# Node stage of a graph-attention and slot kernel: logits in two column halves with the slots stationary, dispatch weights scaled by ScalarE

**Trace summary.** How to read it: one execution, slowest core, us unless ns; L and a number is a source line. 1 busy time by engine, 2 the same in 40 slices (tenths; PEclk the granted TensorE clock), 3 DMA queues, 4 the chain that set the end, 5 groups by cost and what they waited for, 6 DMA issues and landing times.

```text
span 1201.6 us, 26420 instructions
## 1 busy us (share of the span) xinstructions
PE 931.3 (78%) x7622; PEld 747.0 (62%) x7635; DVE 876.2 (73%) x1949; ACT 622.8 (52%) x1563; POOL 465.4 (39%) x791
## 2 busy tenths in 40 slices
PE   2888888256677667745999999999999966768766
PEld 1888888234445444435888888888888745434433
DVE  5777877166787767734999999999999866365545
ACT  1666666246666656604676666666766613112211
POOL 2232233476667666004554445445445431000000
PEclk9999999767877977857999999999999976978889
DMA  3899999467888888587666656665555459999999
GB/s 119 279 328 325 330 339 329 152 198 260 282 273 273 273 261 246 213 321 245 212 216 198 200 188 194 193 192 189 182 183 186 137 217 398 400 372 374 414 414 384
DMA packets 124487, 315.12 MB, mean 262 GB/s; under 512 B 26124, under 2 KB 27640, under 8 KB 124442
## 3 DMA queue, kind: packets, MB, share of 16 engines
q1 hardware_dynamic: 90922, 241.37, 55.8%
q0 software_dynamic: 15488, 51.24, 15.4%
q10 hardware_dynamic: 18032, 21.93, 5.1%
HBM read 202.80 MB, written 126.49 MB: 274 GB/s over the span
## 4 chain that ended last, share of the span: by engine, by line
DVE 32%; PE 20%; DMA 19%; issue 16%; ACT 3%; POOL 3%; DVEq 2%; ACTq 2%; SPq 1%; POOLq 0%
DMA xg<-node_rows,ix_s 8%; DVE gat L1509 6%; DVE x L1512 6%; DMA xa<-x 5%; PE ps L1006 4%; DMA out<-xo 3%; DVE bnn L1514 3%; PE ps L823 3%; PE ps L989 2%; DVE uu L1526 2%; PE ps L764 2%; DVE bnn L1515 2%; PE ps L774 2%; PE ps L974 2%; POOL xg L618 2%
## 5 line engine op out<-in xcount | busy, mean ns | idle before, releaser
L823 PE MATMUL ps<-vv,same 128*128 128x512 f32 x160 | 111.0, 783 | 55.4 <-DVE same L1365 28.9
L914 PE MATMUL ps<-wres,hnT 128*128 128x128 f32 x948 | 120.6, 277 | 2.0 <-ACT hnT L1026 1.8
L764 PE MATMUL ps<-wfc,haT 128*128 128x132 f32 x948 | 121.3, 278 | 0.5 <-ACT table L1026 0.4
L1619 DVE TENSOR_TENSOR xo<-ps,xo 128x768 f32<-128x768 f32 x79 | 75.5, 957 | 57.8 <-PE ps L1006 51.1
L877 PE MATMUL ps<-slT,uT 128*128 128x64 f32 x948 | 114.8, 271 | 0.9 <-ACT uT L1026 0.9
L914 PEld LDWEIGHTS ps<-wres,hnT 128*128 128x128 f32 x948 | 113.3, 194 | 3.4 <-ACT hnT L1026 2.4
L655 POOL DMA_INDIRECT agg<-seg_rows,ixn x80 | 86.9, 1086 | 71.7 <-POOL ixn L652 67.9
L764 PEld LDWEIGHTS ps<-wfc,haT 128*128 128x128 f32 x948 | 113.6, 191 | 1.3 <-issue 0.9
L877 PEld LDWEIGHTS ps<-slT,uT 128*128 128x128 f32 x948 | 112.1, 192 | 1.3 <-ACT uT L1026 1.3
L1026 ACT ACTIVATE haT<-ps 128x768 f32<-128x768 f32 x79 | 64.1, 811 | 78.9 <-PE ps L774 78.8
L618 POOL DMA_INDIRECT xg<-node_rows,ix_s x80 | 85.3, 1066 | 45.0 <-issue 24.6
(11 more groups left out here) (243 smaller groups left out, 2163.9 us busy)
## 6 DMA issues: line engine op xcount, KB each, us to landing
wr<-w SPq DMA_DIRECT2D x32, 1152.0 KB, 14.7
seg_rows<-zo SPq DMA_DIRECT2D x80, 396.0 KB, 4.3
node_rows<-frow SPq DMA_DIRECT2D x78, 396.0 KB, 3.8
xn<-x SPq DMA_DIRECT2D x79, 384.0 KB, 3.4
xa<-x SPq DMA_DIRECT2D x78, 384.0 KB, 4.5
x_dram<-x SPq DMA_DIRECT2D x78, 384.0 KB, 2.5
out<-xo SPq DMA_DIRECT2D x78, 384.0 KB, 11.7
xo<-x_dram ACTq DMA_DIRECT2D x54, 384.0 KB, 12.3
```

Of the source, the lines that this page charges most:

```text
L764: last = mm(bank(4 + 2 * b + c // 3, FC, c % 3 * FC), haT[:, b, c * P:(c + 1) * P], wfc[:, c, :], start=True, stop=True)
L823: mm(bank(2 * b), same[:, j, :], vv[:, j, 0:512], start=True, stop=True)
L914: last = mm(bank(3, P, c * P), hnT[:, c * P:(c + 1) * P], wres[:, :], start=True, stop=True)
```

**Starting point.**

| what | value |
|---|---|
| median of 3 runs | 1204.3 us (1199.35 to 1204.32) |
| profiled execution | 1203.34 us, its span 1201.6 us |
| busy over the span: PE, PEld | 931.3 us (78%), 747.0 us (62%) |
| busy over the span: DVE, ACT, POOL | 876.2 (73%), 622.8 (52%), 465.4 us (39%) |
| 720 to 780 us, in the node stage: PE, DVE, ACT busy of 60 us | 58.24, 55.80, 40.97 |
| granted TensorE clock in 720 to 780 us | 1.00 |

**Task.**

```python
# x: 10000 x 768.  First a graph attention over 10000 edges, then a slot layer.
x = x + gnn(layernorm(x), W_fc, attn_l, attn_r, W_res, src, dst)       # relu(res + agg)
xn = rms_norm(layernorm(x), norm_weight)
tok = l2_normalize(xn)
sl = l2_normalize(slots) * scale[:, None]                 # 64 slots x 768
logits = jnp.einsum('sd,btd->bst', sl, tok)               # <- multiplied in another way
dispatch_w = jax.nn.softmax(logits, axis=-1)              # over the 10000 nodes
combine_w = jax.nn.softmax(logits, axis=-2)               # over the 64 slots
y = jnp.einsum('btd,bst->bsd', xn, dispatch_w)            # weights scaled per node <- by another engine
y = gelu(einsum('sio,bsi->bso', fc1, y) + b1)
y = einsum('sio,bsi->bso', fc2, y) + b2
x = x + jnp.einsum('bsd,bst->btd', y, combine_w)
```

**Patch.** The logits of a tile were six accumulating products with the tile's transposed columns stationary and the slots moving. Now the slots are stationary (64 columns) and the tile moves (128 columns); the even work is split in two: columns 0 to 2 of the six accumulate in PSUM rows 0 to 63, columns 3 to 5 in rows 64 to 127. ScalarE copies that 128 x 128 result to `slg`, and one more matmul, with `slg` stationary against two stacked identities `pair`, adds the halves and turns them to nodes by slots. The logits use one bank where they used two. `group_weights` moves from one VectorE instruction for three tiles to three ScalarE instructions.

```diff
+        pair = sb("pair", [P, S])
+        slg = scratch("slg", [P, P])
...
-            def slot_logits(st, par):
+            def half_logits(st):
+                pe.wait_ge(n_ev3, st.t + 1)
+                if st.after(1):
+                    pe.wait_ge(n_sl, st.t)
+                for i in range(C // 2):
+                    for half in range(2):
+                        c = half * (C // 2) + i
+                        last = mm(ps[half * S:(half + 1) * S, HALVES * 512:HALVES * 512 + P], slT[:, c, :],
+                                  uT[:, c * P:(c + 1) * P], start=(i == 0), stop=(i == C // 2 - 1))
+                last.then_inc(n_lg, 1)
+
+            def slot_logits(st):
                 k = st.slot % NG
-                pe.wait_ge(n_ev3, st.t + 1)
-                if k == 0 and st.after(6):
-                    pe.wait_ge(n_L, st.div(3) - 1)
-                for c in range(C):
-                    last = mm(bank(LOGITS[par], S, k * S), uT[:, c * P:(c + 1) * P], slT[:, c, :], start=(c == 0), stop=(c == C - 1))
-                last.then_inc(n_lg, 1)
+                pe.wait_ge(n_sl, st.t + 1)
+                if k == 0 and st.after(3):
+                    pe.wait_ge(n_L, st.div(3))
+                mm(bank(LOGITS, S, k * S), slg[:, :], pair[:, :], start=True, stop=True).then_inc(n_ls, 1)
...  (TensorE, node_step)
                 if st.after(2):
-                    back = st.shift(-2)
-                    slot_logits(back, back.slot // NG % 2)
+                    half_logits(st.shift(-2))
                 if k == 0 and st.after(6):
                     group_inputs(st.div(3) - 2, NG, P, st.slot)
                 if st.after(1):
                     pe.wait_ge(n_ev1, st.t + (1 if tail else 2))
                     u_transposes(st.shift(-1))
+                if st.after(2):
+                    slot_logits(st.shift(-2))
                 if not tail:
                     x_products(st.shift(1))
...  (ScalarE)
+            def group_weights(q, par, tiles, rows):
+                act.wait_ge(g_back, q + 1)
+                act.wait_ge(n_gam, q + 1)
+                for j in range(tiles):
+                    last = nc.scalar.activation(pg[0:rows, j, :], ps[0:rows, 6 * 512 + j * S:6 * 512 + (j + 1) * S],
+                                                ACT.Copy, scale=gam[0:rows, par, j:j + 1])
+                last.then_inc(g_pg, 1)
+            def halves(st):
+                act.wait_ge(n_lg, st.t + 1)
+                if st.after(1):
+                    act.wait_ge(n_ls, st.t)
+                copy(slg[:, :], bank(HALVES, P)).then_inc(n_sl, 1)
...  (ScalarE, node_step)
                     ev1(st.shift(1))
+                if st.after(2):
+                    halves(st.shift(-2))
+                if not (isinstance(st.t, int) and st.t == FULL):
                     hh(st.shift(2))
...
                     square(back, back.slot // NG % 2)
+                if st.slot % NG == 2 and st.after(5):
+                    group_weights(st.div(3) - 1, (st.slot // NG + 1) % 2, NG, P)
...  (VectorE)
-                dve.wait_ge(n_lg, q * NG + tiles)
+                dve.wait_ge(n_ls, q * NG + tiles)
...
-            def group_weights(q, par, tiles, rows):
-                dve.wait_ge(g_back, q + 1)
-                dve.wait_ge(n_gam, q + 1)
-                v.tensor_tensor(pg[0:rows, 0:tiles, :],
-                                ps[0:rows, 6 * 512:6 * 512 + tiles * S].rearrange("p (k s) -> p k s", s=S),
-                                gam[0:rows, par, 0:tiles].unsqueeze(2).broadcast_to([rows, tiles, S]), ALU.mult)\
-                    .then_inc(g_pg, 1)
...  (VectorE, node_step)
-                if k == 2 and st.after(5):
-                    group_weights(st.div(3) - 1, 1 - par, NG, P)
```

More of the change, by code:

```diff
@@ L261, in build @@
         ysum = scratch("ysum", [P, HD])
-        scratch("n_pad", [P, 64])
         hn = scratch("hn", [P, 3, D])
@@ L275, in build @@
         exT = scratch("exT", [P, 2, 2 * P], BF16)
-        scratch("f_pad", [P, 1744])
+        scratch("f_pad", [P, 1808])
         wr2 = scratch("wr2", [P, RX, WQ])
@@ L282, in build @@
         xo = scratch("xo", [P, XO, D])
-        scratch("o_pad", [P, 13888 + 2 * WQ])
+        scratch("o_pad", [P, 13952 + 2 * WQ])
         yf = scratch("yf", [P, D])
@@ L324, in build @@
             "n_ix n_zero n_hh n_t1 n_ev1 n_mm n_sum n_x1 n_bn n_mv n_u n_sq")
-        n_t3, n_ev3, n_lg, n_pw, n_gam, n_tok, n_L, n_keep = sems(
-            "n_t3 n_ev3 n_lg n_pw n_gam n_tok n_L n_keep")
+        n_t3, n_ev3, n_lg, n_sl, n_ls, n_pw, n_gam, n_tok, n_L, n_keep = sems(
+            "n_t3 n_ev3 n_lg n_sl n_ls n_pw n_gam n_tok n_L n_keep")
         g_init, g_lt, g_max, g_neg, g_exp, g_back, g_pg, g_y, g_l, g_ya = sems(
@@ L366, in starts @@
             return isinstance(n, int) and n < 2
-        LOGITS = (5, 2)
+        HALVES, LOGITS = 2, 5
         QL = FULL // NG
@@ L950, in _ @@
             last_step = Step(FULL, FULL // NU, 0, P)
-            slot_logits(last_step.shift(-1), (QL - 1) % 2)
+            half_logits(last_step.shift(-1))
             pe.wait_ge(n_ev3, FULL)
             u_transposes(last_step)
+            slot_logits(last_step.shift(-1))
             group_transpose(QL - 1, (QL - 1) % 2, NG, P, False)
-            slot_logits(last_step, QL % 2)
+            half_logits(last_step)
+            slot_logits(last_step)
             group_back(QL - 1, NG, P)
@@ L1187, in _ @@
             last_step = Step(FULL, FULL // NU, 0, P)
+            halves(last_step.shift(-1))
             ev3(last_step)
             square(last_step, QL % 2)
+            halves(last_step)
             group_exp(QL - 1, (QL - 1) % 2, NG * P, False)
+            group_weights(QL - 1, (QL - 1) % 2, NG, P)
             group_exp(QL, QL % 2, TAIL, False)
+            group_weights(QL, QL % 2, 1, TAIL)
             act.wait_ge(o_cw, 2)
@@ L1273, in _ @@
             v.tensor_copy(ident_b[:, :], ident[:, :])
+            for half in range(2):
+                rows = slice(half * S, (half + 1) * S)
+                v.tensor_copy(pair[rows, :], ident[rows, rows])
             dve.wait_ge(s_pool, POOL_SET + 2)
@@ L1470, in group_logits @@
                 v.tensor_tensor(lg[:, par, 0:tiles, :],
-                                bank(LOGITS[par], tiles * S).rearrange("p (k s) -> p k s", s=S),
+                                bank(LOGITS, tiles * S).rearrange("p (k s) -> p k s", s=S),
                                 tok[:, par, 0:tiles].unsqueeze(2).broadcast_to([P, tiles, S]), ALU.mult).then_inc(n_L, 1)
@@ L1538, in _ @@
             group_scale(QL - 1, False)
-            group_weights(QL - 1, (QL - 1) % 2, NG, P)
             group_sum(QL - 1)
@@ L1543, in _ @@
             group_scale(QL, False)
-            group_weights(QL, QL % 2, 1, TAIL)
             group_sum(QL)
```

**After the run.** The kernel now needs 0.61% less time.

With the change the kernel takes 1195.43 us in the median (1193.23 to 1199.04, 12 runs), the kernel before 1204.01 us (1196.74 to 1208.71, 12 runs). The ratio is 0.9939, 95% interval 0.9919 to 0.9960: faster by some 7.3 us (4.8 to 9.8). The profiled execution took 1198.9 us, its span is 1197.2 us.

A forecast was written before the change was run, and what follows sets the result against it. The prediction took VectorE's chain of waits in the node stage as the bound, with TensorE almost as full. Rounds falling from 15.50 to 15.3 us give 26 x 0.2 = 5.2 us, less 0.5 for the tail: 1199.5 us, range 1193 to 1208.

The forecast's parts named there:

- The term of VectorE: Node stage: without the scaling, 0.35 us per group with 0.08 already overlapped, VectorE's round falls from 15.50 to about 15.23 us.
- The other term: Node stage, round through TensorE and ScalarE: gains 0.65 us, pays 0.3 for the copy, 0.25 for the extra product; near 15.3.
- The feared case: Logits: halves don't overlap at 128 columns, stay at 1.45 us; round 0.45 us longer, 1216 us; slower by over 0.5%: 0.15.
- the case that was given 0.38: Whole kernel: faster by over 0.5%, chance 0.38.
- the one given 0.47: Whole kernel: time within 0.5% of the kernel before, chance 0.47.
- The last sum: Node stage: 26 rounds shorter by 0.2 us each, 5.2 us, less some 0.5 us of tail, giving 1199.5 us.
- the longer tail: End of the node stage: takes some 0.5 us longer with the change, set against the 5.2 us gain.

**Why the prediction was right, and what it missed.**

**Main cause.** In the node stage VectorE's own program sets the round of three tiles. The round is the time from one tile's sum `gat` on VectorE to that of the tile three further on. The change takes the scaling of the dispatch weights, 0.35 us of which 0.27 stood alone, off VectorE, and the round falls from 15.47 to 15.27 us, 5.1 us over the stage. Cheaper logits alone brought nothing: with the halves and the scaling left on VectorE the round was 15.47 us and the time 1201.92 us, ratio 0.9993 (0.9972 to 1.0013). They are the second condition: with the scaling moved and the old logits the round was 15.36 us and the ratio 0.9988 (0.9965 to 1.0011). In every second round GpSimd's copy of the logits then fell onto a small instruction of VectorE, which took 0.31 us instead of 0.19, and TensorE's product ended only 0.15 us ahead of its use; that cost 0.06 and 0.03 us per round. With the scaling moved and two of six logit products left out, no halves at all, the round was 15.28 us and the ratio 0.9950 (0.9926 to 0.9974), as with the change.

**The round.** The forecast was that it falls from 15.50 to 15.3 us, since VectorE alone would come to 15.23 and the way through TensorE and ScalarE, as the longer of the two, to near 15.3. It came to 15.27. The term of VectorE is right: every second round is 15.23 us. (15.50 was itself read from one of the longer rounds; they alternate between 15.44 and 15.50, mean 15.47.) The other term is wrong, and that the sum hit is in part luck. The change was priced at 0.65 - 0.3 - 0.25 = 0.10 us of gain on the way through both engines. With VectorE made lighter (a third of the statistics left out) that way closed in 15.02 us with the old logits and in 14.70 with the halves, a gain of 0.32; the forecast of 15.3 was 0.6 us too long for it. In the kernel after it holds nothing: TensorE's product ends 0.33 us ahead of its use, and `gat` comes 0.52 us behind `ysum`, as before. What lifts the round from 15.20, which is 15.47 less 0.27, to 15.27 is a gap of 0.26 us instead of 0.15 on VectorE ahead of `bn_aggr` in every second round, which no term of the forecast has. It is there in the three kernels with the full statistics and the scaling on ScalarE, also with TensorE relieved of two of six logit products, and not in the two with the scaling on VectorE; where the logits are not in halves it lies ahead of `uu` instead. What causes it stays open.

**The halves.** The forecast was that two products in separate column halves run side by side at 128 columns, 0.8 us instead of 1.45, and that the extra product costs 0.25. They took 0.88, and 0.21. The Trainium skill, "TensorEngine Tiling (Array Packing)", section "Performance Considerations", names this move for a streaming side of at most 64 columns: swap the operands and tile the columns twofold; its section "Overview" puts the gain at up to twofold. The trace has 1.45 / 0.88 = 1.65. Its section "Key Properties" says that a change of tiling mode drains TensorE; the weight loads of the halves do start after a gap of 0.17 us, marked as issue, which fits, though no run here isolates it.

**Where the saved TensorE time went.** The halves save 3 x (1.45 - 0.88) = 1.71 us of logit products per round and pay 3 x 0.21 = 0.63 for the extra products. Of the rest the round shows nothing with the scaling left on VectorE, and 15.355 - 15.275 = 0.08 us with it moved. With VectorE made lighter the old logits held the round at 15.02 us with TensorE busy in 60.00 of 60 us; with the halves it was 14.70. Even then ScalarE's 0.82 us copy of the transposes stands between TensorE's pieces, since the shorter logits no longer cover it. The forecast had said that the round would meet the saving only in part.

**The cost of the scaling on ScalarE.** Some 0.31 us apiece were forecast. They are 0.304, and the three overlap to 0.70. The Trainium skill, "ScalarE: Activation LUTs", section "What ACT_TABLE_LOAD costs", says that back-to-back ACTIVATEs overlap by about 93 ns; 3 x 0.304 - 0.70 = 0.21 for two overlaps is 0.11 each, which agrees roughly. They end before TensorE asks for them.

**The feared case.** The strongest way to slower was that the halves don't overlap and stay at 1.45 us, which was priced at 0.45 us per round and 12 us in all. At 0.88 it did not occur. The price was too high, as it was added to the round of before, which TensorE did not set: TensorE's own round with the old logits is 15.02 us, three extra products make it 15.02 + 0.63 = 15.65, and that is 0.18 above 15.47. Over 26 rounds this is some 5 us, an estimate that leaves ScalarE's waits out.

**The time.** 1199.5 us was forecast, a gain of 4.8, likeliest within 0.5%; measured were 1195.43 us, inside the range, and a ratio of 0.9939, a gain of 7.3 us (4.8 to 9.8), or 0.6%. So it fell into the case that was given 0.38, not into the one given 0.47. The last sum was 26 rounds of 0.2 us less 0.5 for the longer tail. Its two terms hold in the traces: the stage to the last `gat` is 5.15 us shorter, and from there to VectorE's copy `yT`, with which the stage's sums are handed on, it is 974.82 - 952.67 = 22.15 us after against 976.42 - 954.82 = 21.60 before, 0.55 longer. That makes 4.6 us, as forecast. Some 2.7 us of the central value of the gain are not accounted for by the node stage. The parts outside differ by more than that from profile to profile: the first `gat` comes at 558.82 us after and at 555.82 before; from the last `gat` to the end it is 1201.6 - 954.82 = 246.8 us before and 1197.2 - 952.67 = 244.5 after, but with the halves alone, whose stage is as long as before's, 1198.5 - 954.82 = 243.7. Whether the change gives anything there stays open; the interval reaches down to 4.8 us, close to the 4.6 that the stage accounts for.

**What to carry to other kernels.**

When two engines are both 93% to 97% busy in a pipelined stage, the busier one need not be the one that sets the round: here TensorE with 58.24 of 60 us did not, and VectorE with 55.80 did. Cutting the one that is behind changes nothing. To find which it is, measure the lead, from a product's end to its use: 0.36 us where there was room, 0.15 where VectorE waited for the product. Cutting the engine that sets the round can give less than its own time, and less than the distance to the next engine's limit: of 0.27 us 0.11 came with the old logits, although TensorE alone could have closed the round in 15.02 us, as small instructions met at other moments and TensorE was late in every second round. So such changes are tried together as well as alone. When a forecast is the longest of several ways, each way needs its own run: here the way that was held for the longest was 0.6 us too long, and the total did not show it. A product with 64 streaming columns is worth turning round into two column halves where TensorE sets the round, but price its extra copy and its extra product on the path, not in busy time.

**What the runs showed of the hardware.**

- Two accumulations into PSUM rows 0 to 63 and 64 to 127 run side by side in fp32 at 128 columns: 12 instructions in 0.88 us, where 12 of full width and 128 columns take 1.56.
- A VectorE instruction of one element per lane, `lrun` with both tensor inputs in SBUF, took 0.307 us instead of 0.194 when GpSimd's copy ran beside it, and ended when that copy ended (724.15 + 0.31 = 724.46 against 724.09 + 0.35 = 724.44). The Trainium skill, "SBUF — State Buffer", section "SBUF: two separate sides", says that VectorE with two SBUF inputs and a GpSimd operation that reads SBUF exclude each other for a whole instruction; this row agrees. Why GpSimd came to that place later in this kernel was not traced.
- The 0.11 us that VectorE loses in every second round after the change appears as a gap of 0.26 us instead of 0.15 ahead of a small statistics instruction. The profile names only VectorE's own instruction before it, so its cause stays open.
